# Expert tiles that write their own output rows, in a fused audio tower with a mixture of experts

## The diff under test

A row of the sorted list for common experts (`xc_dram`) now has 386 elements: `h2` (192), `x2` (192), the number of the token's output row, and its weight. A row of the list for unique experts (`xu_dram`) has 194: `x2`, number and weight. Rows without a token have the number 1 << 20, which the bounds check of the indirect DMA leaves out. VectorE writes the weights into `x2` before each scatter, and for the second one waits for the first to have ended.

For each tile VectorE keeps number and weight in `meta`. For a common tile it adds weight x bias to the loaded `h2` (`attended`), and then weight x product of the second layer; an indirect DMA writes these rows of the output. For a unique tile an indirect DMA first reads the rows of the output back, once all common stores have ended, and the sum is written to the same place. The final gathers, the two loops of VectorE that added them and the 16 stores are gone. The next load into `xt_tok` waits for `attended` in a common tile, where it waited for the transposes. GpSimd issues the unique scatter in groups of four between the stores of common tiles 22 to 29. The transposes read the same 192 elements of x from their new place in the row.

```diff
@@ -46,8 +46,10 @@
 UNIQUE = (TOKENS - CAP + NE * (P - 1)) // P
 UNIQUE += (COMMON + UNIQUE) % 2
 TILES = COMMON + UNIQUE
-ROWS = TILES * P
-TRASH = [ROWS, ROWS + PAIRS * P]
+TRASH = [COMMON * P, UNIQUE * P]
+XROW = C2 + 2
+ROW = C2 + XROW
+SKIPPED = 1 << 20
 
 
...
@@ -412,11 +414,11 @@
         trs = sb("trs", [P, 1])
 
         NT = PAIRS + DEPTH
-        h2 = sb("h2", [P, PAIRS, C2])
-        x2 = sb("x2", [P, PAIRS, C2])
+
+        rows = sb("rows", [P, PAIRS, ROW])
+        h2, x2 = rows[:, :, 0:C2], rows[:, :, C2:ROW]
         lg = sb("lg", [P, NT, 2 * NE])
-        x2_flat = x2[:].rearrange("p j n -> p (j n)")
-        h2_flat = h2[:].rearrange("p j n -> p (j n)")
+        rows_flat = rows[:].rearrange("p j n -> p (j n)")
 
 
         def place(j):
...
@@ -579,9 +581,10 @@
             load_pair(0)
             sp.wait_ge(inited, 1)
 
-            for c in range(0, TILES, 2):
-                sp.dma_start(xs_dram[c * P:(c + 2) * P, :].rearrange("(a p) n -> p a n", p=P),
-                             zrow.unsqueeze(1).to_broadcast([P, 2, C2])).then_inc(cleared, 16)
+            for part, tiles, n in ((xc_dram, COMMON, ROW), (xu_dram, UNIQUE, XROW)):
+                for c in range(0, tiles, 2):
+                    sp.dma_start(part[c * P:(c + 2) * P, :].rearrange("(a p) n -> p a n", p=P),
+                                 zrow[:, ROW - n:ROW].unsqueeze(1).to_broadcast([P, 2, n])).then_inc(cleared, 16)
             with sp.Fori(0, PAIRS - 1) as i:
                 sp.wait_ge(xn_ready, i + 1)
                 load_pair(i + 1)
...
@@ -598,43 +601,32 @@
                              w2[e * FF:(e + 1) * FF, :].rearrange("(c p) n -> p c n", p=P)).then_inc(w_load, 16)
 
 
-            def load_tile(row, k):
-                sp.dma_start(xt_tok[k], xs_dram[bass.ds(row, P), :]).then_inc(x_load[k], 16)
-
-            def store_tile(t, k, rows):
-                rows, row = (yc_dram, t * P) if rows == "common" else (yu_dram, (t - COMMON) * P)
-                sp.dma_start(rows[bass.ds(row, P), :], y_tok[k]).then_inc(y_store[k], 16)
-
-            def steps(g, rows):
+            def load_tile(t, k, kind):
+                if kind == "common":
+                    sp.dma_start(xt_tok[k], xc_dram[bass.ds(t * P, P), :]).then_inc(x_load[k], 16)
+                else:
+                    sp.dma_start(xt_tok[k][:, C2:ROW], xu_dram[bass.ds((t - COMMON) * P, P), :]).then_inc(x_load[k], 16)
+
+            def steps(g, before, kind):
 
                 for k in range(2):
-                    sp.wait_ge(xt_ps, 2 * g + (k + 1))
-                    load_tile((2 * g + 2 + k) * P, k)
-                    if rows[k]:
-                        sp.wait_ge(y_sb, 2 * g + (k + 2))
-                        store_tile(2 * g + (k - 1), 1 - k, rows[k])
+                    if before == "common":
+                        sp.wait_ge(row_sum, 2 * g + (k + 1))
+                    else:
+                        sp.wait_ge(xt_sb, 2 * g + (k + 2))
+                    load_tile(2 * g + 2 + k, k, kind)
+
             sp.wait_ge(scattered[0], 16 * PAIRS)
             for k in range(2):
-                load_tile(k * P, k)
-            steps(0, (None, "common"))
-            with sp.Fori(0, half - 2) as g:
-                steps(g + 1, ("common", "common"))
+                load_tile(k, k, "common")
+            with sp.Fori(0, half - 1) as g:
+                steps(g, "common", "common")
             sp.wait_ge(scattered[1], 16 * PAIRS)
-            steps(half - 1, ("common", "common"))
-            steps(half, ("common", "unique"))
-            with sp.Fori(0, UNIQUE // 2 - 2) as g:
-                steps(g + (half + 1), ("unique", "unique"))
-            for t in range(TILES - 3, TILES):
-                sp.wait_ge(y_sb, t + 3)
-                store_tile(t, t % 2, "unique")
-
-
-            for q in range(8):
-                sp.wait_ge(mixed_u, (q + 1) * 4)
-                for b in range(2):
-                    sp.dma_start(out[4 * q:4 * q + 4, b, :, :].rearrange("j t n -> t j n"),
-                                 h2[PAD6 * b:PAD6 * b + T6, place(4 * q):place(4 * q) + 4, :]).then_inc(stored, 16)
-            sp.wait_ge(stored, 16 * 16)
+            steps(half - 1, "common", "unique")
+            with sp.Fori(0, TILES // 2 - half - 1) as g:
+                steps(g + half, "unique", "unique")
+            for k in range(2):
+                sp.wait_ge(row_stored[k], 16 * (TILES // 2))
 
         XLOADS = RES0 + 1
 
...
@@ -669,26 +663,47 @@
                     token_rstd(PAIRS - 1 + k[0], k[1])
 
 
-            pool_e.wait_ge(cleared, 16 * TILES // 2)
             offset = bass.IndirectOffsetOnAxis
-            for u in range(2):
-                pool_e.wait_ge(placed, u + 1)
-                for j in range(PAIRS):
-                    nc.gpsimd.indirect_dma_start(xs_dram, offset(ap=dest[:, u, j:j + 1], axis=0), x2[:, place(j), :],
-                                                 None).then_inc(scattered[u], 16)
-
-            pool_e.wait_ge(scattered[1], 16 * PAIRS)
+
+            def scatter(u, j):
+                part, row = ((xc_dram, rows[:, place(j), :]), (xu_dram, x2[:, place(j), :]))[u]
+                nc.gpsimd.indirect_dma_start(part, offset(ap=dest[:, u, j:j + 1], axis=0), row, None
+                                             ).then_inc(scattered[u], 16)
+
+            def row_of(t):
+                return offset(ap=meta[:, 2 * t:2 * t + 1].bitcast(U32), axis=0)
+
+            def read_rows(t):
+
+                pool_e.wait_ge(xt_sb, t + 2)
+                pool_e.wait_ge(y_sb, t + 1)
+                nc.gpsimd.indirect_dma_start(h_tok[t % 2], None, out_rows, row_of(t), bounds_check=B * T6 - 1,
+                                             oob_is_err=False).then_inc(row_read[t % 2], 16)
+
+            def store_rows(t):
+                pool_e.wait_ge(y_sb, t + 3)
+                nc.gpsimd.indirect_dma_start(out_rows, row_of(t), y_tok[t % 2], None, bounds_check=B * T6 - 1,
+                                             oob_is_err=False).then_inc(row_stored[t % 2], 16)
+
+            pool_e.wait_ge(placed, 1)
+            for j in range(PAIRS):
+                scatter(0, j)
+            for t in range(COMMON):
+                store_rows(t)
+                if t >= COMMON - 12 and t < COMMON - 4:
+                    if t == COMMON - 12:
+                        pool_e.wait_ge(placed, 2)
+                    for j in range(4):
+                        scatter(1, 4 * (t - COMMON + 12) + j)
+
             for k in range(2):
-                pool_e.wait_ge(y_store[k], 16 * (COMMON // 2 + 1))
-            for j in range(PAIRS):
-                nc.gpsimd.indirect_dma_start(x2[:, place(j), :], None, yc_dram,
-                                             offset(ap=src[:, 0, j:j + 1], axis=0)).then_inc(gathered_c, 16)
-
-            for k in range(2):
-                pool_e.wait_ge(y_store[k], 16 * (TILES // 2 + 1))
-            for j in range(PAIRS):
-                nc.gpsimd.indirect_dma_start(yu[:, j, :], None, yu_dram,
-                                             offset(ap=src[:, 1, j:j + 1], axis=0)).then_inc(gathered_u[j // 8], 16)
+                pool_e.wait_ge(row_stored[k], 16 * len(range(k, COMMON, 2)))
+            for t in range(COMMON, TILES):
+                read_rows(t)
+                if t >= COMMON + 2:
+                    store_rows(t - 2)
+            for t in range(TILES - 2, TILES):
+                store_rows(t)
 
         ON_SCALAR = (1, 2, 5)
 
...
@@ -1010,6 +1025,7 @@
             samples(0)
             body(0, first=True)
             dve.wait_ge(cleared, 16 * TILES // 2)
+            nc.vector.tensor_copy(x2[:, :, C2].bitcast(I32), out_ids_sb[:].bitcast(I32))
             with dve.Fori(0, PAIRS - 2) as j:
                 body(j + 1)
             body(PAIRS - 1, with_next=False)
@@ -1111,21 +1127,20 @@
                 then(nc.vector.tensor_copy(expert[:, base:base + tiles], later[:, 0, 0:tiles]))
 
             def token_rows(u):
-                base = 0 if u == 0 else COMMON
-
                 then(nc.vector.tensor_tensor(rt[:, a, :], rt[:, a, :], ps_a[:, 256:384], ALU.add))
                 then(nc.vector.tensor_scalar(begin[:], begin[:], float(P), None, ALU.mult))
                 then(nc.vector.tensor_tensor(mat(a), mat(a), begin[:].unsqueeze(2).to_broadcast([P, NE, PAIRS]), ALU.add))
                 then(nc.vector.tensor_tensor(rt[:, a, :], rt[:, a, :], rt[:, 16, :], ALU.mult))
                 then(nc.vector.tensor_reduce(row(20), mat(a).rearrange("p e j -> p j e"), AX_X, ALU.add))
                 then(nc.vector.tensor_reduce(row(22), mat(16).rearrange("p e j -> p j e"), AX_X, ALU.add))
-                then(nc.vector.tensor_copy(src[:, u, :], row(20)))
-
                 then(nc.vector.tensor_scalar(row(22), row(22), -1.0, 1.0, ALU.mult, ALU.add))
-                then(nc.vector.scalar_tensor_tensor(row(23), ids_sb[:], float(TRASH[u] - base * P), row(22), ALU.add, ALU.mult))
```

(140 more changed lines are left out.)

## What the kernel has to compute

```python
# h: 3968 x 192, the tokens after attention with their residual; x: its layer norm
pc = softmax(x @ Wsc + bsc);  route_c = argmax(pc);  pmax_c = max(pc)
dropped = rank of the token in its common expert, by pmax_c, >= capacity   # capacity 992
scale_c = pmax_c / stop_gradient(pmax_c)
common = _expert_mix(x, route_c, W1c, b1c, W2c, b2c, 4) * scale_c   # gelu(x @ W1 + b1) @ W2 + b2
pu = softmax(x @ Wsu + bsu);  route_u = argmax(pu)
unique = _expert_mix(x, route_u, W1u, b1u, W2u, b2u, 4) * scale_u
out = h + common + dropped[:, None] * unique
```

## Baseline

| | |
|---|---|
| time, median of 3 runs | 2695.48 us (2694.16 to 2697.85) |
| the profiled execution: its own time, and its span | 2697.31 us, 2695.5 us |
| busy over the span: TensorE, VectorE, ScalarE, GpSimd | 87%, 65%, 52%, 7% |
| chain that ended last: share of TensorE, VectorE, issue, GpSimd | 68%, 17%, 6%, 2% |
| first common scatter starts; last one lands | 2235.47 us; 2277.23 us |
| first transpose of an expert tile | 2279.18 us |
| one tile's load from `xs_dram`, issue to landing | 1.9 us |
| one copy of 768 columns of first-layer weights on VectorE | 566 ns |
| read from and written to HBM | 35.88 MB, 21.53 MB |

### Its profile

The page is one execution under the profiler, slowest core; times in us unless marked ns, Lnnn a source line. Parts: engine busy times, 40 slices in busy tenths (PEclk is TensorE's granted clock), DMA queues, the critical chain, the costliest instruction groups (busy, mean ns, idle before and its releaser), DMA issues.

```text
span 2695.5 us, 54720 instructions
## 1 busy us (share of the span) xinstructions
PE 2350.1 (87%) x16042; PEld 1352.8 (50%) x16043; DVE 1760.4 (65%) x4398; ACT 1393.0 (52%) x2437; POOL 180.0 (7%) x215
## 2 busy tenths in 40 slices
PE   3999999999999999999999999999998642999960
PEld 1444444444444444444444444444444432999960
DVE  2777777777777777777777777777776454653341
ACT  1556666666666666666656666666664210323310
POOL 2000000000000000000000000000000004042221
PEclk9999999999999999999999999999999755999985
DMA  4000000000000000000000000000000015122212
GB/s 145 6 6 5 5 5 5 6 8 5 5 5 5 5 5 5 5 5 5 5 5 7 7 5 5 5 5 5 5 0 1 1 47 158 38 77 67 65 50 65
DMA packets 59589, 57.92 MB, mean 21 GB/s; under 512 B 12536, under 2 KB 55384, under 8 KB 59424
## 3 DMA queue, kind: packets, MB, share of 16 engines
q1 hardware_dynamic: 53408, 44.86, 5.9%
q0 software_dynamic: 6144, 12.59, 1.6%
HBM read 35.88 MB, written 21.53 MB: 21 GB/s over the span
## 4 chain that ended last, share of the span: by engine, by line
PE 68%; DVE 17%; issue 6%; POOL 2%; ACT 2%; DVEq 1%; SPq 1%; DMA 0%; POOLq 0%; ACTq 0%
PE ps_y L1347 21%; PE ps_c L1347 12%; PE ps_v L1413 5%; PE ps_r L1424 5%; PE ps_c L1336 4%; DVE pool L984 3%; PE ps_r L1571 2%; PE ps_w L1300 2%; PE ps_c L1571 2%; PE ps_y L1561 2%; PE ps_w L1561 2%; PE ps_y L1562 2%; PE ps_w L1562 2%; DVE pool L963 2%; PE ps_w L1319 1%
## 5 line engine op out<-in xcount | busy, mean ns | idle before, releaser
L1347 PE MATMUL ps_y<-pool 128*128 128x500 f32 x1816 | 912.6, 605 | 7.8 <-DVE pool L963 5.7
L750 ACT ACTIVATE pool<-pool,aff_sb 128x500 f32<-128x500 f32 (+2 forms) x557 | 428.2, 769 | 222.4 <-DVE pool L984 221.3
L740 ACT ACTIVATE pool<-pool 128x500 f32<-128x500 f32 (+2 forms) x592 | 337.9, 571 | 379.5 <-DVE pool L971 258.5
L971 DVE TENSOR_TENSOR pool<-ps_y,pool 128x500 f32<-128x500 f32 x454 | 307.7, 678 | 222.3 <-PE ps_y L1347 131.6
L984 DVE TENSOR_TENSOR pool<-pool,ps_r 128x500 f32<-128x500 f32 (+2 forms) x592 | 359.4, 607 | 119.6 <-PE ps_r L1424 82.4
L1347 PE MATMUL ps_c<-pool 128*128 128x500 f32 (+2 forms) x1004 | 417.4, 521 | 17.3 <-ACT pool L734 15.0
L1347 PEld LDWEIGHTS ps_y<-pool 128*128 128x128 f32 x1816 | 299.6, 190 | 218.0 <-issue 170.8
L963 DVE TENSOR_TENSOR pool<-pool 128x500 f32<-128x500 f32 x454 | 286.4, 672 | 16.5 <-ACT pool L718 12.8
L1424 PEld LDWEIGHTS ps_r<-parts,select_sb 128*128 128x128 bf16 x2368 | 147.3, 98 | 294.6 <-issue 224.3
L1424 PE MATMUL ps_r<-parts,select_sb 128*128 128x125 bf16 (+2 forms) x2368 | 220.0, 214 | 35.3 <-DVE pool L984 24.7
L1347 PEld LDWEIGHTS ps_c<-pool 128*128 128x128 f32 x1004 | 171.5, 195 | 147.7 <-issue 82.5
(11 more groups left out here) (229 smaller groups left out, 3143.9 us busy)
## 6 DMA issues: line engine op xcount, KB each, us to landing
pool<-in_xt SPq DMA_DIRECT2D x480, 19.5 KB
xs_dram<-h SPq DMA_DIRECT2D x31, 192.0 KB, 2.9
pool<-xs_dram SPq DMA_DIRECT2D x62, 96.0 KB, 1.9
pool<-in_w SPq DMA_DIRECT2D x8, 576.0 KB
yc_dram<-pool SPq DMA_DIRECT2D x34, 96.0 KB
pool<-in_w SPq DMA_DIRECT2D x8, 384.0 KB
out_dram<-h SPq DMA_DIRECT2D x16, 186.0 KB
yu_dram<-pool SPq DMA_DIRECT2D x28, 96.0 KB
```

The costliest lines, as they stand in the source:

```text
L740: nc.scalar.activation(sq[:, k % 2, 0:n], ycp[:, k % YCOPIES, 0:n], ACT.Square).then_inc(sq_done, 1)
L750: nc.scalar.activation(dst, src, ACT.Identity if layer == 7 else ACT.Gelu, bias=aff_sb[:, 1, layer:layer + 1], scale=aff_sb[:, 0, layer:la ...
L971: nc.vector.tensor_tensor(ycp[:, k % YCOPIES, :], ps_y[:, 0 if first else 1, 0:N], shared, ALU.add).then_inc(added, 1)
L1347: return mm(wide(bank), w, rows, start=start, stop=stop)
```

## Expected

The prediction took TensorE to bound the kernel during the 62 expert tiles, then a serial tail. Removing the tail and adding other costs gave 2695.5 - 87 + 14 = 2622 us, range 2608 to 2645 us.

## On the chip

Run time went down by 1.7%.

| | before | after |
|---|---|---|
| time, median | 2695.19 us | 2648.9 us |
| ratio, 95% interval | | 0.9828 (0.9817 to 0.984) |
| span of the profiled execution | 2695.5 us | 2646.0 us |
| TensorE, VectorE, ScalarE, GpSimd busy | 87%, 65%, 52%, 7% | 89%, 67%, 53%, 8% |
| first common scatter to the end of the span | 460.0 us | 402.7 us |

What follows compares the result with a forecast made beforehand.

Steps and rivals of the forecast that it cites:

- the 14 us: Time added ahead of the last tile: about 2 us scatter and loads, about 5 us common-to-unique step, 7 us VectorE's work.
- The tail: After the last tile, 93.3 us with TensorE idle would shrink to one indirect store of 6 us, giving back about 87 us.
- Search and placing: Expert tiles beside the search and token placing: VectorE's second sum, small copy and register load per tile cost 7 us.
- From common to unique tiles: At this step, two indirect transfers in series, up to 12 us against a tile's 5, lose about 5 us.
- Common scatter and first loads: Before the expert tiles, twice the bytes add about 2 us, as GpSimd's issue at 0.98 us each sets the pace.
- The rival that every tile would be delayed by more than 1.4 us: Over 62 tiles, VectorE's longer chain and round trips lose over 87 us, giving about 2700 us; chance of slower 0.03.

## Looking back

### Why the prediction was wrong in size and right in direction

**Main cause of the outcome.** Before the change 93.65 us passed between the last tile's sum and the end, in 32 gathers, additions and 16 output stores with TensorE idle. The change leaves 7.39 us, one indirect store and its landing, 86.3 us less. With this tail alone left out of the old kernel, the last sum came within 1.3 us of its old place and the time fell from 2691.9 to 2607.2 us. Against these 86.3 us stand 36.8 us that the change gives back ahead of the last tile; 49.5 us are left in the profiled spans (2695.5 to 2646.0 us), and 46.3 us in the medians (2695.2 to 2648.9 us).

**The step that failed.** The prediction's sum was 2695.5 - 87 + 14: a tail worth 87 us, and 14 us given back for the common scatter, the step from common to unique tiles, and VectorE. The terms that were missing from the 14 us are GpSimd's queue, 12.7 us, and a later start of the expert stage, 7.9 us.

**The tail.** The prediction took 87 us for it, from the chain of waits: 93.3 us less 6 us for an issue and a landing. The traces show 86.3 us, so this term was right within 1 us.

**What the sum left out: GpSimd's queue.** The prediction had no term for the unique scatter, which moved between the output stores of tiles 22 to 29 in groups of four. One indirect DMA holds GpSimd for 0.96 us and more, with 0.30 us to the next; four and a store take 6.4 to 6.7 us, against a tile's 4.85 us. Both numbers could be read from the trace before the change: 64 scatters there took 0.98 us each with 0.30 us between them, and the prediction itself put a tile at 5 us. The backlog grows until VectorE waits 2.5 us for a store that must free its buffer, and TensorE waits 6.9 us for the first unique tile, which can't be loaded before the scatter has ended. Tiles 27 to 33 took 41.81 us for 29.10 us. With three scatters per tile from tile 16 on, these tiles took 28.80 us, and from the first common scatter to the end it was 389.7 us instead of 402.7. This is the largest single miss, 12.7 us.

By the Trainium skill, page "Perfetto Trace Analysis", section "Per-instruction lifecycle: what the profiler-reported window actually captures", the window of a DMA issued by GpSimd ends when its descriptors are made, not when the data has moved. The trace agrees: the rows of about 1 us are the time in GpSimd's queue, and stores to the output landed 2.1 to 3.9 us after issue, 2.4 us in the median. In tiles 22 to 29 it was the time in the queue that ran out, since one issue followed the other at 0.30 us.

**Search and placing.** Predicted 7 us for VectorE's longer work per tile, measured 7.0 + 2.4 = 9.4 us. The mechanism held: VectorE was not full (busy for 35.4 of 59 us in the search), yet its longer chain of small steps per tile left TensorE gaps (busy for 53.2 of 59 us, 58.3 before). Without the sum of residual and bias and its register load, tiles 0 to 10 took 56.77 us, for 60.61 with it and 53.61 before the change. That is 3.8 of the 7.0 us; what makes the other 3.2 us wasn't separated.

**From common to unique tiles.** Predicted 5 us, measured 1.4 us. VectorE does wait 3.5 us for the first rows read back, but TensorE has other work meanwhile and idles for 1.1 us of it. Tile 34 came 2.7 us late, and tile 35, whose read was issued only 1.35 us behind the first, made up 1.2 us of it. The round trips of each unique tile cost nothing: tiles 35 to 61 take 122.87 us in both kernels. This overestimate made up for part of the other misses.

**Common scatter and first loads.** Predicted 2 us, as GpSimd's issue sets the pace; measured 5.3 us. The issue did keep its pace: the last of the 32 scatters starts 39.6 us after the first, for 39.4 before, and the first transpose comes 1.2 us later. What was missing is that the scatter, with twice the bytes, runs beside the loads of the expert weights, for which VectorE's search waits. Until these loads end the DMA engines are full, and the scatter moves 2.32 MB there instead of 0.99 (0.2 MB more of the weights were left too, as their loads began 0.7 us later against the first scatter). The wait ends 18.6 us after the first scatter instead of 15.1, and the first matmul of the experts starts 48.3 us after it instead of 44.9. From there to the first tile's sum, part of it at the lower granted clock of 0.50, which lasted until 54.1 us for 50.1, come the remaining 2 us; they weren't separated.

The old kernel with nothing changed but the rows that h2 and x2 lie in also came to its first tile 3.8 us later after the scatter. Its weight loads already moved less before the scatter began (276 GB/s for 291, with the DMA engines full in both), where the new kernel with the same rows moved 294 GB/s, and its clock stayed at 0.50 until 56.9 us. So that run doesn't show that the wide rows cost anything.

**Ahead of the experts.** The prediction took the convolution stage as unchanged; in the profiles the first scatter came 7.9 us later. Two things lengthen the stage. A pair of clips takes 62.54 us instead of 62.43 us, about 3 us in all; that stays unexplained, as neither more bytes cleared at the start (62.43 us per pair) nor the wider rows (62.45 us) bring it. And TensorE's granted clock fell in 15 pairs for 8, about 1.2 us each. From the first pair's rows to the last's these make 10.2 us; 1.6 us come back ahead of that stretch and 0.7 us behind it.

How often the clock falls differs between executions: 0, 11, 14 and 15 times in one profile each of the new kernel and three variants of it, 7 to 9 in those of the old one and three variants. The variant without a fall, in which only the address of one copy is formed in another way, took 2631.6 us in that execution and 2642.1 to 2651.4 us in three others. So some 17 us hang on the falls, and whether the new kernel brings more of them than the old one, or its executions happened to, isn't settled.

Four windows of the kernel after show a fall, at one place of the loop in two pairs that follow each other: the stretch that runs ahead of the fall, and the stretch of the fall (busy of TensorE, its weight loads, VectorE, ScalarE and GpSimd; granted clock, DMA share, GB/s).

```profile
361.00:364.00 3.00, 1.65 (x15) 0.75 (x15) 2.61 (x9) 1.79 (x4) 0.00 (x0) 1.00 0.00 0
365.60:368.80 3.20, 3.20 (x7) 2.08 (x7) 0.68 (x1) 2.88 (x6) 0.00 (x0) 0.50 0.00 0
424.70:427.70 3.00, 1.65 (x15) 0.71 (x15) 2.61 (x9) 1.79 (x4) 0.00 (x0) 1.00 0.00 0
429.30:432.50 3.20, 3.07 (x28) 1.72 (x27) 1.62 (x4) 2.92 (x7) 0.00 (x0) 1.00 0.00 0
```

TensorE is busy for 1.65 of 3 us in both pairs, and the clock falls to 0.50 behind the first and stays at 1.00 behind the second. The level of 0.50 is 1.2 GHz of 2.4 GHz; the Trainium skill, page "TensorE: Matmul & The Clock Gate", Part 1, names these two levels, and the trace shows no third. What decides which pair is hit wasn't settled.

**The range.** It was 2608 to 2645 us, and the median fell 4 us outside. The profiled span is 23.5 us above the sum of 2622.5 us: 12.7 us for the queue, 7.9 us ahead of the experts, 3.3 us for the common scatter, 2.4 us for search and placing and 0.7 us for the tail, less the 3.6 us by which the step to the unique tiles was put too high. With three scatters per tile the kernel took 2628.4 us, 6 us from the forecast, but only 13.0 us of that gain are the queue's; the rest came ahead of the first scatter, and by the 13.0 us alone it would be 2635.9 us, inside the range too. The rival that every tile would be delayed by more than 1.4 us did not come: the last 26 tiles are not delayed at all.

### What to carry to other kernels

When work moves from a tail into a pipeline, make a sum for the queue of the engine that now issues it: instructions per tile times their time in the queue, against the tile's period, in the tile where most of them meet. A queue that is 8% busy over the span can be overfull for eight tiles, and spreading the same transfers over eleven tiles gave back 13 us here. Compare traces by stretches of equal work, so that what differs between executions (here the clock in the convolution stage) isn't put down to the change. And where a scatter or load grows, look for what else is on the DMA engines at that time and who waits for it.

### What the runs showed of the hardware

An indirect DMA of 128 rows holds GpSimd for 0.97 to 1.07 us in the mean and 0.30 us to the next, whether its rows have 768 bytes (0.98 us, scatter) or 1,544 (0.97 us), as scatter or as gather. While the DMA engines were full, a scatter took its bytes from the loads beside it: with 2.32 MB scattered instead of 0.99, the weight loads ended 17.6 instead of 14.5 us after the first scatter, although GpSimd issued at the same pace. And the granted clock of TensorE fell for 3.4 us at a time within a loop in which TensorE is busy for 96% of the time, none to 15 times in 2,000 us, at about 1.2 us each.
